# Expert loads sent ahead of the attention's mask rows, Toeplitz rows in eight chunks, D term on GpSimd

**Profile.** The page is one execution under the profiler, slowest core; times in us unless marked ns, Lnnn a source line. Parts: engine busy times, 40 slices in busy tenths (PEclk is TensorE's granted clock), DMA queues, the critical chain, the costliest instruction groups (busy, mean ns, idle before and its releaser), DMA issues.

```text
span 166.4 us, 3807 instructions; the slowest of 8 cores (158.7 to 166.4 us)
## 1 busy us (share of the span) xinstructions
PE 137.5 (83%) x1054; PEld 100.0 (60%) x1054; DVE 108.9 (65%) x227; ACT 96.7 (58%) x186; POOL 71.4 (43%) x119
## 2 busy tenths in 40 slices
PE   6999997689999209999996529999799998699862
PEld 4676764579989209999875416455344333578651
DVE  3846175436555003699999694788777898775972
ACT  6764952279626058766420404536988899866840
POOL 3009297863754037899610980142233420100730
PEclk9999999999999855999999975899999999999995
DMA  5999949920632821548121000000000000000001
GB/s 136 242 301 309 319 180 299 278 77 4 188 106 51 178 106 31 164 125 236 33 87 63 33 0 0 0 4 0 0 4 2 2 4 0 6 0 0 0 0 65
DMA packets 5801, 15.12 MB, mean 91 GB/s; under 512 B 678, under 2 KB 1973, under 8 KB 5429
## 3 DMA queue, kind: packets, MB, share of 16 engines
q1 hardware_dynamic: 5781, 14.88, 30.2%
HBM read 14.21 MB, written 0.67 MB: 89 GB/s over the span
## 4 chain that ended last, share of the span: by engine, by line
PE 45%; issue 14%; DVE 14%; DMA 10%; ACT 9%; SPq 6%; DVEq 1%; ACTq 0%
PE bank L1188 8%; PE bank L1226 5%; PE bank L1295 5%; DMA w_raw<-in_experts 5%; PE bank L1280 5%; DMA small<-in_small 4%; PE bank L1320 4%; PE bank L1342 3%; PE bank L1099 3%; SPq L426 2%; DVE xn L345 2%; ACT work L712 2%; DVE x_all L875 2%; SPq L438 2%; PE bank L1097 2%
## 5 line engine op out<-in xcount | busy, mean ns | idle before, releaser
L488 POOL TENSOR_TENSOR w_low<-w_raw,w_high 128x512 fp32r<-128x512 f32 x18 | 22.9, 1280 | 20.8 <-ACT w_high L583 20.5
L1226 PE MATMUL bank<-w_raw,y 128*128 128x256 f32 x72 | 19.9, 402 | 8.7 <-ACT scaled_out L657 7.1
L991 DVE TENSOR_REDUCE mx<-bank 128x2 f32<-128x512 f32 x32 | 21.1, 688 | 7.0 <-PE bank L1295 6.6
L1188 PE MATMUL bank<-x_high,w_high 128*128 128x256 f32 x72 | 23.5, 326 | 0.1
L1188 PE MATMUL bank<-x_high,w_low 128*128 128x256 f32 x72 | 20.9, 290 | 0.0
L1188 PE MATMUL bank<-x_low,w_high 128*128 128x256 f32 x72 | 20.9, 290 | 0.0
L1226 PEld LDWEIGHTS bank<-w_raw,y 128*128 128x128 f32 x72 | 13.3, 203 | 10.9 <-issue 9.6
L712 ACT ACTIVATE work<-bank 128x512 f32<-128x512 f32 x32 | 17.3, 603 | 2.0 <-PE bank L1320 1.5
L865 DVE SCALAR_TENSOR_TENSOR y<-bank,small,gl 128x256 f32<-128x256 f32 x18 | 8.6, 480 | 14.1 <-ACT gl L638 8.3
L1078 PE MATMUL bank<-warm 128*128 128x256 bf16 x63 | 16.2, 296 | 1.6 <-DVE warm L763 1.6
L1079 PE MATMUL bank<-warm 128*128 128x256 bf16 x63 | 16.1, 296 | 0.0
(11 more groups left out here) (194 smaller groups left out, 308.4 us busy)
## 6 DMA issues: line engine op xcount, KB each, us to landing
w_raw<-in_experts SPq DMA_DIRECT2D x18, 384.0 KB, 8.0
front<-in_toeplitz SPq DMA_DIRECT2D x4, 512.0 KB, 9.4
front<-in_w_fc SPq DMA_DIRECT2D x1, 1024.0 KB, 5.6
front<-in_w_proj SPq DMA_DIRECT2D x1, 1024.0 KB, 9.5
pick_q<-in_pick_q SPq DMA_DIRECT2D x1, 576.0 KB, 10.4
att_k_dram<-kpart SPq DMA_DIRECT2D x3, 128.0 KB, 3.6
kz<-att_k_dram SPq DMA_DIRECT2D x2, 192.0 KB
ctx_t<-in_ctx_t SPq DMA_DIRECT2D x1, 256.0 KB, 3.3
```

What stands on the lines that cost most here:

```text
L488: nc.gpsimd.tensor_tensor(w_low[:, s, :], w_raw[:, j % WR, 0:WU], w_high[:, s, :].bitcast(F32), ALU.subtract).then_inc(w_low_ok, 1)
L991: nc.vector.tensor_reduce(mx[:, u, i % KB, :, i // KB], bank[:, g % 3, :].rearrange("p (e s) -> p e s", e=2), AX_X, ALU.max).then_inc(redu ...
L1188: mm = nc.tensor.matmul(o, w[:, j % WS, c], xs[:, k, :], start=(k == 0 and n == 0), stop=(k == KB - 1 and n == 2))
L1226: mm = nc.tensor.matmul(o, y[:, j % 3, P * b:P * b + P], w_raw[:, j % WR, WU:WE], start=(j != 1 and (b == 0 or j in HELPED)), stop=(j >= S ...
```

**Starting point.**

| | before |
|---|---|
| time, median of 3 (lowest to highest) | 168.77 us (168.09 to 169.82) |
| profiled execution: its own time | 168.21 us |
| span of the profile (core 5, the slowest; all cores 158.7 to 166.4) | 166.4 us |
| busy: PE, PEld | 137.5 us (83%), 100.0 us (60%) |
| busy: DVE, ACT, POOL | 108.9 us (65%), 96.7 us (58%), 71.4 us (43%) |
| chain that ended last | PE 45%, issue 14%, DVE 14%, DMA 10%, ACT 9%, SyncE queue 6% |
| load of expert weights | 18 of 384 KB, median 8.0 us from issue to landing |
| granted TensorE clock, mean of a core | 0.936 to 0.967 |

**Task.**

```python
x = x + conv(ctx, ctx, layernorm(x), ssm_kernel, D)   # 16 heads of 8 channels
x = x + ffn(layernorm(x), ...)                        # 16 experts top 2, 2 shared experts
x = x + attention(layernorm(x), ctx, mask, mask, ...) # 16 heads, 256 positions
x = x + ternary_ffn(x, W_fc, W_proj)

def conv(k, v, q, ssm_kernel, D):
    kv = einsum('bhil,bhjl->bijhl', k, v)
    y = irfft(rfft(kv, 2 * L) * rfft(ssm_kernel, 2 * L))[..., :L]
    out = y + kv * D[None, None, None, :, None]
    return einsum('bijhl,bhil->bjhl', out, q)

def attention(...):   # q, k, v: dense projections of target and source
    dot = mask * (q . k / sqrt(8)) - (1 - mask) * 1e6
    return softmax(dot) * mask . v
```

**Change tried.** Toeplitz rows are loaded in eight chunks of one pair each, all of them ahead of `ctx` and the small constants. All expert loads are issued before the mask stores (`aug_dram`) and the copies of the mask rows into `qs` and `kz`. The addition of the D term to x goes from VectorE to GpSimd, between its first and second split of weights. On VectorE the first normalisation goes ahead of the constants of the D term, the input of that term behind four scalings, and the second normalisation of batch row 1 ahead of a split.

```diff
-TH = H // 4
+TH = 2
@@ sync
-            toeplitz_load(0)
+            for c in range(CONV_PAIRS):
+                toeplitz_load(c)
+            sp.dma_start(ctx[:, :], a["ctx"]).then_inc(ctx_in, DMA)
             sp.dma_start(small[:, :], a["small"]).then_inc(small_in, DMA)
-            sp.dma_start(ctx[:, :], a["ctx"]).then_inc(ctx_in, DMA)
-            toeplitz_load(1)
-            toeplitz_load(2)
-            toeplitz_load(3)
...
+            sp.dma_start(mask_all[:, :], a["mask_rows"]).then_inc(mask_in, DMA)
             sp.dma_start(b2[CT:CT + NE, :], a["b2"]).then_inc(b2_in, DMA)
-            sp.dma_start(mask_all[:, :], a["mask_rows"]).then_inc(mask_in, DMA)
...
-            for j in range(WR, WR + 2):
+            for j in range(WR, NE):
                 weights_load(j)
             sp.wait_ge(aug_step, AUG_STEPS)
             for t, slots in enumerate((SLOTS_Q, SLOTS_K)):
                 for s in range(NSLOT):
                     sp.dma_start(aug_dram[:, t, 1 + s], aug[:, t, 1 + slots[s], :]).then_inc(aug_out, DMA)
             sp.dma_start(aug_dram[:, 1, 0], aug[:, 1, 0, :]).then_inc(aug_out, DMA)
-            weights_load(WR + 2)
...
-            for j in range(WR + 3, NE):
-                weights_load(j)
 
             sp.wait_ge(k_parts, 1)
             spill(sp, kpart, att_k_dram, k_spilled)
@@ gpsimd
-            pool.wait_ge(d_in_ok, 1)
+            pool.wait_ge(xn_ok, 2)
             for k in range(KB):
                 for b in range(B):
                     conv_outer(nc.gpsimd, 1, k, b, kv2_ok)
...
-            for j in range(WS):
+            weights_low(0)
+            pool.wait_ge(d_ok, 1)
+            x_flat = x_all[:, :, :].rearrange("p b l -> p (b l)")
+            nc.gpsimd.tensor_tensor(x_flat, x_flat, rest[:, 1, :], ALU.add).then_inc(d_added, 1)
+            for j in range(1, WS):
                 weights_low(j)
@@ vector: norm_apply(dve, 0, b) and conv_scale(0..3) now stand ahead of the D term's input and constants
             conv_scale(6)
-            dve.wait_ge(d_ok, 1)
-            x_flat = x_all[:, :, :].rearrange("p b l -> p (b l)")
-            nc.vector.tensor_tensor(x_flat, x_flat, rest[:, 1, :], ALU.add).then_inc(d_added, 1)
             conv_scale(7)
...
             norm_mean(dve, 1, 1)
+            norm_apply(dve, 1, 1)
             split_first(0)
-            norm_apply(dve, 1, 1)
             split_first(1)
@@ tensor
-                pe.wait_ge(toep_in[m // 2], DMA)
+                pe.wait_ge(toep_in[m], DMA)
```

More of the change, by code:

```diff
@@ L277, in build_in @@
         sem(n) for n in ("ctx_in", "x_in", "pick_in", "ctx_t_in", "small_in", "bv_in", "b2_in", "mrow_in", "mask_in"))
-    toep_in = [sem(f"toep_in{c}") for c in range(H // TH)]
+    toep_in = [sem(f"toep_in{c}") for c in range(CONV_PAIRS)]
     w_in = [sem(f"w_in{n}") for n in range(WR)]
@@ L783, in _ @@
                 norm_mean(dve, 0, b)
[L784 to L788, removed]
             for b in range(B):
                 norm_apply(dve, 0, b)
-            dve.wait_ge(ctx_in, DMA)
-            dve.wait_ge(xn_ok, 2)
-            nc.vector.tensor_tensor(rest[:, 0, :], xn[:, :, :].rearrange("p b l -> p (b l)"), ctx[:, :], ALU.mult).then_inc(d_in_ok, 1)
             def conv_scale(m):
@@ L802, in _ @@
                 conv_scale(m)
+            dve.wait_ge(ctx_in, DMA)
+            dve.wait_ge(xn_ok, 2)
+            nc.vector.tensor_tensor(rest[:, 0, :], xn[:, :, :].rearrange("p b l -> p (b l)"), ctx[:, :], ALU.mult).then_inc(d_in_ok, 1)
+            dve.wait_ge(small_in, DMA)
+            dve.wait_ge(head_ok, 1)
+            nc.vector.tensor_tensor(head_d[:, :], head_of[:, :], dcol, ALU.mult).then_inc(head_ok, 1)
+            dve.wait_ge(head_ok, 2)
+            nc.vector.tensor_copy(spread_d[:, :, :], head_d[:, :].rearrange("p (h o) -> p h o", o=1).broadcast_to([P, H, HD])).then_inc(head_ok, 1)
             dve.wait_ge(count_ok, 1)
@@ L1452, in lay_out @@
         "pick_q": pick_q,
-        "toeplitz": rows.reshape(P, H // TH, TH, L).transpose(1, 0, 2, 3),
+        "toeplitz": rows.reshape(P, CONV_PAIRS, TH, L).transpose(1, 0, 2, 3),
         "bv": get["L1_xattn_bv"],
```

**After the run.** The edit saved 5.8% of the run time.

| | before | after |
|---|---|---|
| time, median of 4 (lowest to highest) | 169.23 us (168.09 to 169.82) | 159.34 us (158.91 to 159.69) |
| ratio, 95% interval | | 0.942 (0.936 to 0.948) |
| profiled execution: its own time | 168.21 us | 159.33 us |
| span of the slowest core (all cores) | 166.4 us (158.7 to 166.4) | 157.7 us (154.7 to 157.7) |

The change takes 9.9 us off. The cores, which lay 7.7 us apart, now lie 3.0 apart. Page of the profile after (core 3, 0.1 us shorter than core 7, the slowest): busy times, the chain by engine, and the row of the expert loads with their median time to landing.

The account below looks back on a forecast made before the run. The expert stage was taken as the bound where the change acts, held up by one load. 168.8 - 9.3 (hold-up) - 2.5 (front) = 157.0 us; with fast cores pointing to 155 to 157, it took 156.3, range 152.5 to 160.0 us.

Parts of the forecast that it names:

- The hold-up behind load 10: Expert stage, core 5: issuing load 10 earlier removes 7.05 us of TensorE idling plus 2.3 us of slower products, 9.3 us.
- Load 10 is slow beside the mask copies: Expert stage: load 10 takes 7.81 us beside the copies, 3.82 on core 2, explaining most of the distance between cores.
- The front: Before the router: D term off VectorE 1.5 us; earlier Toeplitz chunk and normalisations about 1 us; 2.5 us in the sum.
- GpSimd is free between two weight splits: At the front: the D term's addition, 1.77 us on VectorE, moves to free GpSimd and the sum stays hidden there.
- Six us of slack for the key stack: Before the attention: mask stores and copies now precede storing the keys, ready far ahead; some 6 us of slack left.

**Why the prediction was right about the cause and 3 us too low.**

The main cause is the place of one weight load in SyncE's queue. Before, load 10 stood behind 13 small mask stores, their landing and ten mask copies, left at 52.2 us on the slowest core and landed at 60. ScalarE waited 7.4 us at its cast, and TensorE idled 7.1 us from 55 us on. In that idle time its granted clock fell to 0.50, the lower of its two levels (1.2 of 2.4 GHz), and stayed there from 57 to 67 us, 5 us into the products behind it. With only the order of the queue changed, the kernel took 161.85 us instead of 169.42, which is 7.6 (5.6 to 8.9) of the 9.9 us; with everything but that order it took 167.63, 1.8 us less.

Point by point:

- **The hold-up behind load 10, put at 9.3 us (7.05 idle, 2.3 at the lower clock): held for the core, too large for the time.** With the queue's order alone, the stretch from the router to the last expert product fell from 56.4 to 46.9 us on core 5, by 9.4. On the fastest core of before it had been 49.0, so only the slow cores had that much to win. The metric is the slowest core, and the prediction took the gain of core 5 off it whole. With that core mended another is the slowest, and the router products start up to 2 us apart on the cores (34.2 to 36.3 us), so the time of that kernel fell by 7.6 and not by 9.4. The prediction also had load 9 ahead of the mask stores; it stands between them and the copies, which changes nothing in the sum.
- **Load 10 is slow beside the mask copies, and that explains the difference between the cores: held in part.** The load does stand behind the copies. On each of the three cores of before where it took over 6 us, it landed 1.3 us behind the last packet of a copy; that packet came 6.5 us after the load's issue on core 5 and 1.8 us after it on core 2, the fastest. In the changed kernel, with no copy ahead of it, load 10 landed within 2.9 to 3.7 us on every core. But it is not the amount of the copies: with the data of eight of the ten cut to a forty-eighth, the kernel still took 167.87 us, and load 10 6 to 8 us on two cores. What draws the copies out on the slow cores is the backlog, the two loads of 384 KB that leave within 2.5 us behind load 10. When these were held back until load 10 had landed, the last packet of a copy came 2.1 to 3.9 us after its issue, load 10 needed 3.6 to 5.3 us to its cast everywhere, and the kernel took 165.66 us. About half of the queue's cost (3.6 of 7.6 us) was this backlog, the rest the late issue. The forecast time did not suffer, as either reading removes the whole wait. Whether it is a core's own backlog or that of another core, and why it hits some cores and hardly others, stays open. In 26 executions of the kernel before, the slowest core was an odd-numbered one 23 times, which no run here explains.
- **The front, 2.5 us: nearly held as a sum (2.2), and its larger term was mis-sized.** The middle of the cores' first router products moved from 34.2 to 31.9 us. The D term was put at 1.5 us, from its 1.77 us on VectorE just ahead of the last scaling. It was worth 1.0 on core 5, because that scaling waits 0.62 us for TensorE in any case. The rest, 1.2, is left for the other orders and the Toeplitz chunks, which no run takes apart.
- **GpSimd is free between two weight splits, so the D term is hidden there: missed, and it cost 1 us.** GpSimd had the time at 21 us, but the operations behind it in its program moved back, while VectorE's moved forward. On core 5 the multiplication by the mask rows began at 34.8 us instead of 33.7, VectorE's one-hot comparison at 34.9 instead of 37.4. So the multiplication, 1.28 us, fell upon the comparison, which took 1.33 us instead of 0.22; TensorE idled 0.98 us. With the addition back on VectorE the kernel took 159.38 us, against 159.55 with it on GpSimd: the move bought nothing that could be measured. By the Trainium skill, "SBUF — State Buffer", section "SBUF: two separate sides", a VectorE operation with two inputs in SBUF and a GpSimd operation that reads SBUF exclude each other for a whole instruction. The trace agrees: the comparison started under 0.03 us behind the GpSimd operation and ended under 0.1 us behind its end, and on core 4, where it came in time, it took 0.23 us and GpSimd's operation 1.38.
- **Six us of slack for the key stack: missed.** The prediction expected the keys to be ready some 6 us ahead of their use, and gave no landing time for the six copies that bring them from DRAM. They need 11.5 us after the last issue, and in the changed kernel TensorE waited 0.8 to 1.2 us for them on four cores, in a second profile of it 1.8 us on core 7. The sum could be made on core 5: before, 8.6 us were left to spare; measured from the last expert product, the last copy left 9.5 us later in the changed kernel, as the queue and the stage both moved, and TensorE waited the missing 0.9. With the 13 mask stores back in their old place and only the copies behind the loads, the wait was gone on every core and the kernel took 158.98 us against 159.55, a difference within the intervals.
- **The tail.** On three cores, the slowest among them, the granted clock was at its lower level ahead of the end (0.50 from 152 to 154 us on core 5, 0.85 on core 2), and the stretch from the first score product took 59.8 to 60.0 us instead of 59.0. In a second profile of the same kernel it took 58.7 to 59.0 on all cores, so this is no steady part of the time.

The terms add up to 11.8 us, the forecast of 156.3 us lay 12.5 below the 168.8 it started from, and 9.9 came: inside the range of 152.5 to 160.0, near its end. The queue is short by 1.7 us (7.6 of 9.3), since the slowest core is another one then, and the front by 0.7 (1.8 of 2.5), in which stands the collision on GpSimd (1.0). The late keys cost 0.6 us by the medians. These shares are read from single traces and from medians whose intervals are as wide, so they are estimates.

**What to carry to other kernels.**

Where one queue issues all DMAs in order, a load with a deadline belongs ahead of small transfers without one, and a hold-up can cost more than the late issue: here the loads that left at once behind the late one were worth 3.6 us of the 7.6. When the metric is the slowest core, ask which core is the slowest once the slow one is mended, before taking its whole gain off the time. Before moving an operation to an engine with idle time, follow everything behind it in that engine's program to the next point where it runs beside VectorE, not only the place where it lands. When a transfer is pushed back, take its landing time from the trace, not only its issue time, before calling the rest slack.

**What the runs showed of the hardware that was not expected.**

- Six copies of keys from DRAM into 8 to 24 partitions each, 768 KB in all, took 11.5 us to land after the last issue. In that time the DMA engines moved 66 GB/s and were 20% busy, some 3 of 16, while expert loads of the same run moved 384 KB into 128 partitions in 3.4 us.
- Loads issued behind a load could make it land much later: load 10 took up to 8.0 us to its cast with two more right behind it and at most 5.3 us without. The Trainium skill, "DMA: Bandwidth & Descriptors", section "Queues, rings and completion order", says that each DMA engine consumes descriptors in ring order. The trace agrees: on core 5 before, the last packet of a copy began at 58.7 us, and the loads 10, 11 and 12 behind it landed at 60.0, 61.0 and 61.9. So what the later loads drew out were the small copies ahead of load 10, and load 10 waited for these.
- Adding a wait to the queue made the kernel 2.4% faster.
- The VectorE addition of 128x512 with both inputs in SBUF took 1.75 to 1.78 us where it began behind one of GpSimd's weight splits, and 0.83 to 0.85 us where it began ahead of it; then the split took 1.72 us instead of 1.28. A product of the same shape with one input in PSUM took 0.68 or 0.69 us in all of these.
